# Pixels reordered for a mix in 64x64 tile products, part of p2 placed inside the mix, x1 stored by SyncE

### What does this kernel compute?

```python
x = x + window_mix(_gn(x), fc_w, fc_b)     # 4x4 windows of shifted pixels, 16x16 matrix per channel -> x1
x = x + triangle(_gn(x), z2, z3, ...)      # _gn: group norm over 32 groups of the last axis
def triangle(z1, z2, z3):
    a, b_, c = LN(z1), LN(z2), LN(z3)      # over the 64 channels of a pixel
    z12 = lin(a, l1) * sigmoid(lin(a, g1)); z13 = lin(a, l2) * sigmoid(lin(a, g2))
    p2 = lin(b_, l3) * sigmoid(lin(b_, g3)); p3 = lin(c, l4) * sigmoid(lin(c, g4))
    z = einsum('bikc,bkjc->bijc', p2, z12) + einsum('bikc,bjkc->bjic', p3, z13)
    return elu(sigmoid(lin(a, g5)) * lin(LN(z), l5))
```

### What was edited?

The host orders the pixels of a tile by halves of the windows, so that the 128x128 mix matrix has two diagonal 64x64 blocks. A slot is four 64x64 products; those of the second bank write to the opposite half of the partitions. Each bank has its own semaphore counts, and the mix uses two pairs of banks (4 to 7). Eight of p2's late units (16 to 23) are turned after slots 3, 5, 16, 18, ..., 26 and projected one slot later, into banks 2 and 3. The eight units left are all copied by ScalarE and gated by GpSimd. The stores of x1 are issued by SyncE, with three of p2's loads among them. Three units of z12 instead of two are normalized by VectorE, and ScalarE loads the square root's table ahead of its wait. The diff, cut to its core:

```diff
-        mix_w = [mz.take(P) for _ in range(WB)]
+        mix_w = [mz.take(C) for _ in range(WB)]
-        MIX_STATS = {GN_STATS + 1: 13, GN_STATS + 2: 20, GN_STATS + 3: MIXSLOTS - 5}
-        BY_DVE = [UNITS_SET + e for e in (6, 7)]
+        MIX_STATS = {GN_STATS + 1: 12, GN_STATS + 2: 16, GN_STATS + 3: 24}
+        MIX_TURNS = {m: UNITS_SET // 2 + n for n, m in enumerate((3, 5, *range(16, 28, 2)))}
+        MIX_PROJECTS = {m + 1: unit for m, unit in MIX_TURNS.items()}
+        AFTER_MIX = UNITS_SET // 2 + len(MIX_TURNS)
+        STORES_BEFORE = {GN_STATS + 1: 2, GN_STATS + 2: 3, GN_STATS + 3: 9}
+        ROOT_AT, MEANS_AT = AFTER_MIX + 6, (AFTER_MIX + 2, AFTER_MIX + 4)
+        BY_DVE = [UNITS_SET + e for e in (5, 6, 7)]
...
# SyncE
-                for n in range(4, CHUNKS_SET):
-                    load(n)
+                load(GN_STATS)
+                for n in range(NXCHUNK):
+                    for chunk in STORES_BEFORE:
+                        if n == STORES_BEFORE[chunk]:
+                            load(chunk)
+                    store_x1(n)
...
# GpSimd
-                for unit in range(half, UNITS_SET):
+                early = half + CHUNK_UNITS
+                for unit in range(half, early + 1):
                     normalize(unit)
                 pool.wait_ge(st_A, 32 * len(X_A))
-                for u in range(half, LIN_UNITS):
+                gate_copied(half)
+                gate_copied(half + 1)
+                for unit in range(early + 1, UNITS_SET):
+                    normalize(unit)
+                    if early + 2 <= unit < AFTER_MIX + 4:
+                        gate_copied(unit - CHUNK_UNITS)
+                for u in range(AFTER_MIX, UNITS_SET):
                     gate_copied(u)
...
# TensorE
-                    wait(pe, x1_r, m - 2)
                     for b in range(2):
-                        at = (2 + 2 * (m % 3) + b) * BANK
+                        wait(pe, x1_r, 2 * (m - 2) + b + 1)
+                        at = (4 + 2 * (m % 2) + b) * BANK
                         x = xr[k][:, (2 * b + part) * BANK:(2 * b + part + 1) * BANK]
-                        ins = pe.matmul(ps[:, at:at + BANK], mix_w[k // PER_WB + WB // 2 * b], x, start=True, stop=True)
-                    ins.then_inc(mixed, 1)
-                    if MIXSLOTS - 10 <= m < MIXSLOTS - 2:
-                        keep_clock(2, 0)
+                        w = mix_w[k // PER_WB + WB // 2 * b]
+                        for px in range(2):
+                            of, to = (slice(h * C, (h + 1) * C) for h in (px, px ^ b))
+                            ins = pe.matmul(ps[to, at:at + BANK], w[of, :], x[of, :], start=True, stop=True)
+                        ins.then_inc(mixed, 1)
+                    if m in MIX_TURNS:
+                        turn(MIX_TURNS[m])
+                    if m in MIX_PROJECTS:
+                        project(MIX_PROJECTS[m])
...
-                for u in range(half, UNITS_SET):
-                    if u == half + 5:
-                        keep_clock(8, 7)
-                    turn(u + 2)
+                for u in range(AFTER_MIX, UNITS_SET):
                     project(u)
+                    if u + 2 < UNITS_SET:
+                        turn(u + 2)
...
+                keep_clock(16, 7)
-                for e in range(2, 8):
+                for e in range(8):
                     turn(UNITS_SET + e)
+                    if e < 5:
+                        keep_clock(3, 7)
...
# ScalarE
-                    if part == 1:
-                        stored = st_S if k in X_S else st_A if k in X_A else st_Z if k in X_Z else st_B
-                        act.wait_ge(x1_r, m + 1)
-                        act.dma_start(x1_cols[...], to_cols).then_inc(stored, 16)
-                        act.dma_start(x1_rows[...], to_rows).then_inc(stored, 16)
+                    if m in MIX_TURNS:
+                        copy_turned(MIX_TURNS[m])
+                    if m in MIX_PROJECTS:
+                        sigmoid(MIX_PROJECTS[m])
+                        copy_linear(MIX_PROJECTS[m])
...
-                for u in range(half, UNITS_SET):
-                    if u == half + 4:
+                for u in range(AFTER_MIX, UNITS_SET):
+                    if u == ROOT_AT:
+                        act.activation(x_mv[:, 1:2], eps, ACT.Sqrt)
                         act.wait_ge(gn_var, 2)
                         act.activation(t_a, t_b, ACT.Sqrt).then_inc(gn_root, 1)
...
# VectorE
-                dve.wait_ge(gated, LIN_UNITS)
-                for u in range(LIN_UNITS, UNITS_SET):
-                    if u >= UNITS_SET - len(BY_DVE):
-                        scale(BY_DVE[u - UNITS_SET + len(BY_DVE)])
-                    gate(u)
+                for unit in BY_DVE:
+                    scale(unit)
```

More of the change, by code:

```diff
@@ L196, in build @@
         x_tuples = view(factors_3, 0, [[1, NXCHUNK * 4 * 6]])
-        gmat, fcw = view(rstd_x, 0, [[1, 5 * P]]), view(rstd_x, 5 * P, [[1, P]])
+        gmat, fcw, fc_half = (view(rstd_x, at, [[1, n]]) for at, n in ((0, 5 * P), (5 * P, P), (6 * P, 2 * C)))
         def in_A(n):
@@ L217, in build @@
         m_tuples = mz.take(WB * ROWWIN * 3)
-        mix_w = [mz.take(P) for _ in range(WB)]
+        mix_w = [mz.take(C) for _ in range(WB)]
+        rs_turned = mz.take(WB // 2)
         lin = [mz.take(UNIT * TILE) for _ in range(2)]
@@ L243, in build @@
         s3_l = [sem(f"z3_stats_loaded{s}") for s in range(2)]
-        st_S, st_A, st_Z, st_B = (sem(f"x1_stored_from_{w}") for w in "SAZB")
+        st_A, st_Z, st_B = (sem(f"x1_stored_from_{w}") for w in "AZB")
+        st_S = [sem(f"x1_stored_from_S{s}") for s in range(len(X_S))]
         g5_st = [sem(f"gate5_stored{s}") for s in range(G5_BUFFERS)]
@@ L335, in slot_banks @@
         def slot_banks(g):
+            if g in MIX_PROJECTS.values() or g == AFTER_MIX:
+                return 2 * BANK, g
             if g < SLOT0[Z12]:
@@ L425, in load @@
                     elif isinstance(before, tuple):
-                        sp.wait_ge(st_S, 32 * len(X_S))
+                        sp.wait_ge(st_S[X_S.index(before[1])], 32)
                     elif before is not None:
@@ L455, in _ @@
                 for dst, name in ((raw, "weights"), (brow[0:2, :], "bias_rows"), (cols, "columns"), (ones2[0:2, :], "ones2"),
-                                  (fcw, "fc_w")):
+                                  (view(fcw, 0, [[1, P + 2 * C]]), "fc_w")):
                     sp.dma_start(dst, io[name]).then_inc(const_l, 16)
@@ L467, in _, with store_x1 @@
                     load(("x", k))
-                for n in range(4, CHUNKS_SET):
-                    load(n)
+                load(GN_STATS)
+                def store_x1(n):
+                    k = MIX_ORDER[n]
+                    wb, h0 = k // PER_WB, k % PER_WB * MIX_H
+                    stored = st_S[X_S.index(k)] if k in X_S else st_A if k in X_A else st_Z if k in X_Z else st_B
+                    sp.wait_ge(x1_r, 4 * (n + 1))
+                    sp.dma_start(x1_cols[:, (wb * ROWWIN + h0) * C:][:, 0:CHUNK // 2], xr[k][:, 0:CHUNK // 2]).then_inc(stored, 16)
+                    sp.dma_start(x1_rows[:, (wb * OWN_H + h0 // 2) * C:][:, 0:CHUNK // 4],
+                                 xr[k][:, CHUNK // 2:][:, 0:CHUNK // 4]).then_inc(stored, 16)
+                for n in range(NXCHUNK):
[3 more added lines that the diff above has]
+                    store_x1(n)
                 sp.wait_ge(st_A, 32 * len(X_A))
@@ L488, in _ @@
                     for r in range(M):
-                        src = x1_cols[r * COLS:(r + 1) * COLS, q * ROWWIN * C:(q + 1) * ROWWIN * C]
-                        sp.dma_start(up_x[q][r:P:M, :].rearrange("h (m c) -> h m c", c=C),
-                                     src.rearrange("m (h two c) -> h two m c", two=2, c=C)[:, 0]).then_inc(up_xl[q], 16)
+                        for half in range(2):
+                            at, n = half * C + r * COLS // 2, COLS // 2
+                            src = x1_cols[at:at + n, q * ROWWIN * C:(q + 1) * ROWWIN * C]
+                            sp.dma_start(up_x[q][r:P:M, half * n * C:(half + 1) * n * C].rearrange("h (m c) -> h m c", c=C),
+                                         src.rearrange("m (h two c) -> h two m c", two=2, c=C)[:, 0]).then_inc(up_xl[q], 16)
                     if q == 1:
@@ L614, in turn @@
                         for t in range(UNIT):
-                            ins = pe.transpose(bank[unit % 2][:, t * P:(t + 1) * P], x[:, t], ident)
+                            o = bank[unit % 2][:, t * P:(t + 1) * P]
+                            if set_of(unit) == Z12:
+                                o = view(o, 0, [[COLS // 2, 2], [COLS, M], [1, COLS // 2]])
+                            ins = pe.transpose(o, x[:, t], ident)
                         ins.then_inc(turned, 1)
@@ L623, in turn @@
                             if set_of(unit) == Z13:
-                                o = view(bank[px], t * COLS, [[P, 2], [1, COLS]])
```

(86 more changed lines are left out.)

14 lines of the change are left out of this document (1 added, 13 removed).

### What does the profiler show before the change?

The page is one execution under the profiler, slowest core; times in us unless marked ns, Lnnn a source line. Parts: engine busy times, 40 slices in busy tenths (PEclk is TensorE's granted clock), DMA queues, the critical chain, the costliest instruction groups (busy, mean ns, idle before and its releaser), DMA issues.

```text
span 458.7 us, 10446 instructions; the slowest of 8 cores (449.6 to 458.7 us)
## 1 busy us (share of the span) xinstructions
PE 397.0 (87%) x3876; PEld 320.6 (70%) x3876; DVE 373.3 (81%) x940; ACT 267.3 (58%) x548; POOL 288.5 (63%) x247
## 2 busy tenths in 40 slices
PE   0687779997999889899998899968899998997993
PEld 0266658532355778687787799867888888997892
DVE  2899988897998754787778895378999996799795
ACT  0145754353555676678786454746677775234795
POOL 0599794340754649999910094076999990792596
PEclk9998699899999899999999999999999999999998
DMA  7999993179664535466856770385555523704965
GB/s 221 326 343 343 335 347 119 68 188 340 230 274 173 195 143 226 176 195 216 312 182 194 201 183 1 93 174 122 168 184 187 184 94 80 198 1 133 227 255 212
DMA packets 51817, 89.97 MB, mean 196 GB/s; under 512 B 35124, under 2 KB 35510, under 8 KB 45112
## 3 DMA queue, kind: packets, MB, share of 16 engines
q1 hardware_dynamic: 44856, 72.54, 50.8%
q10 hardware_dynamic: 6912, 16.78, 10.1%
HBM read 68.34 MB, written 20.97 MB: 195 GB/s over the span
## 4 chain that ended last, share of the span: by engine, by line
PE 50%; DVE 16%; DMA 7%; POOL 6%; ACT 5%; issue 4%; POOLq 0%; ACTq 0%; DVEq 0%
PE ps L641 14%; PE ps L666 12%; DVE arena L983 10%; PE ps L656 8%; PE ps L615 5%; PE ps L625 5%; DMA arena<-x_cols 4%; POOL arena L588 2%; DMA arena<-z 2%; PE ps L595 1%; POOL arena L526 1%; POOL arena L517 1%; PE ps L718 1%; DMA x_rows<-arena 1%; PE ps L787 1%
## 5 line engine op out<-in xcount | busy, mean ns | idle before, releaser
L517 POOL TENSOR_TENSOR arena<-arena 128x512 f32<-128x512 f32 x126 | 157.1, 1267 | 127.5 <-DVE arena L1001 63.9
L641 PE MATMUL ps<-arena 64*128 64x128 f32 x1536 | 116.2, 290 | 8.2 <-DVE arena L1052 4.5
L641 PEld LDWEIGHTS ps<-arena 64*128 64x128 f32 x1536 | 99.6, 195 | 15.3 <-issue 12.7
L825 ACT ACTIVATE arena<-ps 128x512 f32<-128x512 f32 x96 | 57.4, 598 | 54.9 <-PE ps L641 25.2
L1034 DVE TENSOR_TENSOR arena<-arena 128x512 f32<-128x512 f32 x73 | 73.2, 1013 | 6.8 <-POOL arena L517 6.7
L817 ACT ACTIVATE arena<-ps 128x512 f32<-128x512 f32 x128 | 75.9, 596 | 3.8 <-PE ps L615 2.2
L1052 DVE TENSOR_TENSOR arena<-ps,arena 128x512 f32<-128x512 f32 x76 | 51.6, 682 | 22.0 <-ACT arena L825 21.9
L718 PE MATMUL ps<-arena 128*128 128x512 f32 x128 | 59.2, 604 | 4.6 <-ACT arena L887 4.6
L520 POOL TENSOR_TENSOR arena<-arena 128x512 f32<-128x512 f32 x55 | 59.3, 1079 | 4.3
L983 DVE BATCH_NORM_STATS2 arena<-arena 128x6 f32<-128x128 f32 x256 | 53.6, 281 | 10.1 <-DMA arena<-z 9.9
L666 PE MATMUL ps<-arena 128*128 128x128 f32 x512 | 58.2, 276 | 2.5 <-DVE arena L1052 1.4
(11 more groups left out here) (128 smaller groups left out, 469.6 us busy)
## 6 DMA issues: line engine op xcount, KB each, us to landing
arena<-z SPq DMA_DIRECT2D x24, 1024.0 KB, 6.6
arena<-x SPq DMA_DIRECT2D x16, 1024.0 KB, 21.7
arena<-x_cols SPq DMA_DIRECT2D x12, 1024.0 KB, 6.4
x_cols<-arena ACTq DMA_DIRECT2D x16, 512.0 KB, 3.2
x_rows<-arena ACTq DMA_DIRECT2D x16, 256.0 KB, 3.6
sg_d<-arena ACTq DMA_DIRECT2D x16, 256.0 KB, 5.0
arena<-x_rows SPq DMA_DIRECT2D x4, 1024.0 KB, 7.5
arena<-x_cols SPq DMA_DIRECT2D x16, 256.0 KB, 7.1
```

Source lines behind the costliest of these rows:

```text
L517: pool.tensor_tensor(x, x, factor_ap(unit, shift_p, shift_3, shift_x), ALU.add).then_inc(shifted, 1)
L641: ins = pe.matmul(o, x, w, start=True, stop=True)
L825: act.activation(dst, src, ACT.Sigmoid).then_inc(sig, 1)
```

### How long did it take before?

| | before |
|---|---|
| time, median of 2 runs | 460.03 us (454.61 to 465.46) |
| time of the profiled execution | 460.45 us |
| its span on the slowest core (core 4) | 458.7 us |
| spans of the 8 cores | 449.6 to 458.7 us |
| TensorE (PE) busy | 397.0 us, 87% |
| weight loads (PEld) busy | 320.6 us, 70% |
| VectorE (DVE) busy | 373.3 us, 81% |
| ScalarE (ACT) busy | 267.3 us, 58% |
| GpSimd (POOL) busy | 288.5 us, 63% |

### What did the forecast say?

VectorE was taken to bind the mix and p2's 16 late units the stage behind; no net mix change and about 9.5 us saved before the first z12 projection (182 against 191.66 us) gave 450.5 us, range 443 to 459.

### Did it help?

Slower: a run takes 2.7% more time than it did.

| | before | after |
|---|---|---|
| time, median | 458.58 us (10 runs, 454.61 to 465.46) | 474.59 us (11 runs, 467.96 to 478.7) |
| ratio after to before | | 1.0268, 95% interval 1.0211 to 1.0326 |
| profiled execution: its time / span of its slowest core | 460.45 / 458.7 us | 468.6 / 466.5 us (core 2) |
| spans of the 8 cores | 449.6 to 458.7 us | 460.9 to 466.5 us |
| TensorE, weight loads busy | 397.0, 320.6 us | 379.7, 308.8 us |

The change made the kernel slower by 2.7%. In some of the executions behind the 474.59 us the cores of one die took longer at a lower granted clock; the ratio leaves these out. As the profiled core of before was the slowest of its eight by 4 us, the stages are compared by medians over the cores.

A forecast was written before the change was run, and what follows sets the result against it.

The forecast's parts named there:

- no change in the mix: Mix: no net change expected; a 64x64 slot takes 1.88 us or less on TensorE, hand-over delay and earlier p2 loads about cancel.
- 9.5 us saved between its end and the first z12 projection: Behind the mix: first z12 projection at 167 + 12 + 3 = 182 us against 191.66, about 9.5 us saved.
- The step that failed: Mix: eight p2 units move in where ScalarE has room, busy 8.44 of 15.00 us, gaining about 14 us of copies.
- 1 to 3 us for the hand-over: Mix: only two slots of banks instead of three, and each unit put between delays the hand-over, 1 to 3 us.
- earlier loads of p2: Mix: earlier p2 loads give back about as much as the hand-over's delay of 1 to 3 us.
- The rival named in the prediction: Mix: 64x64 products run one after another, 3.76 us a slot, TensorE binds, kernel about 505 us; slower by over 2%: 0.08.
- a second step: Behind the mix: the other eight p2 units take 13.4 us and fit under the 19 us norm chain.
- the 2 us: Norm chain of x1: the square root's table load runs ahead of the root, worth an estimated 2 us.
- the z12 projection 15 us after the norm: Norm to first z12 projection: GpSimd normalizes five units at two 1.06 us passes, perhaps 12 us, then some 3 us of turning.
- The mix was bound by VectorE before: Mix: VectorE binds, busy 15.00 of 15.00 us with statistics that the change keeps in number.
- everything from the first z12 projection on passed through: Stages behind the first z12 projection: bound by TensorE, they should pass on the saving of about 9.5 us.

### Why was the prediction wrong?

The prediction said 450.5 us (443 to 459), faster; the kernel took 474.59 us against 458.58, and the ratio of 1.0268 says slower by 2.7%. It summed no change in the mix, the stage in which the 32 slots' products are made, measured and evicted, and 9.5 us saved between its end and the first z12 projection. Medians over the eight cores say +10.4 us in the mix and -0.4 us behind it; another 1.8 us were lost ahead of the mix and 0.8 us after it, which no run took apart.

**The main cause: the eight units of p2 placed in the mix stretch it by 11.6 us.** With the eight units taken out of the mix and all else of the change kept, the mix fell from 75.9 to 64.3 us, below the 65.5 us of the kernel before. The step that failed is the one that took room on an engine for room in the order: the prediction counted that ScalarE is busy 8.44 of 15.00 us in the mix and that eight units add some 14 us to it, and allowed 1 to 3 us for the hand-over. But TensorE and ScalarE run their programs in order. The unit's projection stood between two slots' products and waited for a copy that ScalarE makes only behind a slot's evictions, which wait for VectorE's statistics. VectorE, the engine that binds the mix, then stood 12.3 us for the products where it had stood 3.1. Putting each projection one slot later, with the same work, gave 3.4 us back (72.5 us); leaving out p2's square roots in the mix, and with them four table loads, gave 1.4 us (74.5 us); both together gave 6.2 us (69.7 us). So order and these loads are a little over half of the 11.6 us. The other 5.4 us is what the units cost beyond that. Of it 3.3 us lie in the mix's first part, where the trace shows VectorE waiting while ScalarE loads the sigmoid's table and copies a unit, and while the next projection waits for the one pair of banks that all these projections share; no run separates these. The prediction also counted on earlier loads of p2 to give 1 to 3 us back. Without the units the mix was 1.2 us shorter than before, which holds that gain together with everything else that changed in it.

**The rival named in the prediction did not come.** It feared the 64x64 products one after another, 3.76 us a slot. They ran side by side: a slot took 1.09 to 1.50 us on TensorE instead of 1.88. The allowance for two pairs of banks instead of three was also not needed, as the mix without units shows.

**Behind the mix, a second step failed: the eight units left did not fit under the norm chain.** The prediction gave them 13.4 us and the norm 17 us, 19 less 2 for the square root's table loaded ahead. On core 2 their projections spread over 19.5 us (157.28 to 176.79), and the norm came after 22.0 us (median of the cores). TensorE reached the last three projections only behind its wait for the second group mean, and ScalarE stood behind them. The table load, in the program ahead of the wait, ran only after the root's input was ready, and the root came 3.7 us after that input, so the 2 us were not gained. Three of VectorE's passes also took 1.65 to 1.80 us beside GpSimd's gates, 2.4 us more together than before. The prediction had the z12 projection 15 us after the norm; it came after 19.5: GpSimd, which now gates every unit, was still gating for 2.8 us after the norm, its ten passes took 12.8 us where 12 were allowed, and the last turnings 3.9 us where 3 were.

Eight units less did shorten the stage: by 8.5 us, from 50.0 to 41.5 us, when one compares the changed kernel without and with units in its mix. But the stage in its new form is 8.1 us dearer to begin with: with sixteen units behind the mix it takes 50.0 us where the kernel before took 41.9. In that kernel VectorE gated the last twelve units and GpSimd began on z12 with the norm; with all gates on GpSimd it began 14.9 us after it. The prediction had no term for that. Moving the second mean and the root behind the last unit let the table load run ahead and gave 4.0 us back (37.5 us for the stage), so this part was order too. With that and the later projections in the mix, the stage took 41.5 us again: the last units ended no earlier, and the second mean now stood behind them. The rows show GpSimd's queue in front of them; no run tested that.

**What held.** The mix was bound by VectorE before (busy 15.00 of 15.00 us), the statistics stayed the same work (51.1 and 51.2 us), and everything from the first z12 projection on passed through nearly unchanged (263.3 and 264.1 us).

### What carries over to other kernels?

Room on an engine in a stage is not room in its queue: before work is put between the steps of a loop that another engine binds, write down for each queue what the inserted instruction waits for, and whether the loop's next step stands behind it. If its input comes from an engine that itself waits for the loop, the insertion closes a ring. One more slot of distance gave back only 3.4 of 11.6 us here, as the inserted units still shared one pair of banks and ScalarE's time: look at the buffers of the inserted work in the same way, and test the loop without it. When work is moved away from a stage, look also at which engine takes over the remainder, and whether that engine's next task there was already waiting.

### What did the runs show of the hardware?

Four 64x64 products with 512 float32 columns, on the four pairs of row half and column half, took 1.09 us on TensorE, where two 128x128 products over the same columns took 1.88. Had only pairs overlapped, two rounds would have taken an estimated 1.88 again, at half of 1.88 each. Where the eviction of the second bank ended half a microsecond behind the first's (106.99 and 106.48 us on core 2 of the changed kernel), the next slot took 1.50 us, still less than 1.88. Over the whole mix a slot took 1.26 us on average (40.2 us for 32 slots), 1.55 without the units (49.5 us) and 1.85 before (59.2 us). The Trainium skill, "TensorEngine Tiling (Array Packing)", section "Key Properties", says that different tiles can execute in parallel; the trace agrees. The same page, section "PSUM Bottleneck", says that tiling speeds up TensorE but not the emptying of PSUM. The runs agree: VectorE's 1.6 us of statistics a slot, read from PSUM, stayed, and the mix without units was only 1.2 us shorter than before, although its products took 0.3 us less a slot.
